# Reordered splits in the second attention's units 0, 5, 6 and 7, and the last row sums of the first attention on VectorE

### Which function is being tuned?

```
# layer 0 attention: 32 heads of 32, 8 key-value heads, rmsnorm on the queries' input
scores = q k^T / sqrt(32);  attn = softmax(scores);  out = attn v;  x += out wo^T
# layer 0 feed-forward: dense 1024x1024 with bias, plus top-2 of 8 rank-16 experts
# layer 1 attention: keys and values come from [context, latents], 1024 + 512 rows
q = latents @ Wq                    # 32 heads of 128
k, v = [context; latents] @ Wk, Wv  # 4 key-value heads of 128
attn = softmax(q k^T / sqrt(128));  out = attn v;  x += out @ Wo
# layer 1 feed-forward: 64 rank-8 experts, top 16, on the core's own 128 rows
```

### What was edited?

- First attention: the second pair of group 6 is added on VectorE, not GpSimd. In group 7, VectorE adds exponentials 0 and 1 and then exponential 2 of each head; only exponential 3 goes straight through the ones matmul. The matmuls over these sums stand at steps 3 and 15 of group 7, before at 5 and 13.
- Unit 0 of the second attention: one query tile of unit 2 goes from chunk 4 to chunk 0, one exponential of unit 1 from chunk 11 to chunk 10, two key pieces from chunks 9 and 10 to chunks 8 and 9, and the splits of five weight tiles to later places.
- Units 5, 6 and 7: weight tiles are split up to four chunks earlier; the remainder of unit 5's values is taken one chunk earlier; unit 6's scaled values stay in their PSUM bank, from where both parts of the split read them.

```diff
@@ -69,7 +69,7 @@
 
 def q_slots(u):
 
-    return (1, 2, 3, 4) if u > 0 else (1, 4, 7, 9)
+    return (1, 2, 3, 4) if u > 0 else (-1, 0, 7, 9)
 
 
 def qt_slot(u):
@@ -98,7 +98,7 @@
 
 
 LATE_PART = {62: 10, 63: 9, 64: 11, 65: 12, 66: 13, 67: 5, 68: 2, 69: 0, 70: 1, 71: 3}
-LATE_AT1 = {52: 67, 53: 68, 54: 70, 55: 72, 60: 84, 61: 85, 62: 88, 63: 90, 64: 92, 65: 94}
+LATE_AT1 = {12: 3, 13: 4, 14: 5, 15: 6, 52: 67, 53: 68, 54: 69, 55: 71, 56: 76, 57: 78, 58: 80, 59: 81, 60: 83, 61: 84, 62: 88, 63: 90, 64: 92, 65: 94}
 
 
 def raw_slot(w):
@@ -390,6 +390,7 @@
         rb0_landed = sem("rb0_landed")
         pair_added = sem("pair_added")
         pair_used = sem("pair_used")
+        last_added = sem("last_added")
         act0_done = sem("act0_done")
         s_ready = sem("s_ready")
         mx_done = sem("mx_done")
@@ -503,7 +504,7 @@
 
 
         def direct0(g, u):
-            return g == KV0 - 1 and u >= 2
+            return g == KV0 - 1 and u == UT - 1
 
         def item0(g, k):
             return (g * NI0 + k)
@@ -587,12 +588,15 @@
             return 6 * (h - 1) + p + 1
 
 
-        K_PIECES = {7: 0, 9: 1, 10: 2}
+        def values_of(u):
+
+            return ps[:, pv_bank(u), :] if u == NU - 2 else act[:, u % 2, :]
 
         def piece_at(u, c):
             h, second = divmod(u, UH)
-            if second == 0 and h + 1 < KV1 and c in K_PIECES:
-                return h + 1, K_PIECES[c]
+            k_pieces = {7: 0, 9: 1, 10: 2} if u > 0 else {7: 0, 8: 1, 9: 2}
+            if second == 0 and h + 1 < KV1 and c in k_pieces:
+                return h + 1, k_pieces[c]
             if second == UH - 1 and h + 1 < KV1 and c in (7, 11):
                 return h + 1, 3 + c // 4 - 1
             if second == 0 and h > 0 and c == 1:
@@ -1078,6 +1082,8 @@
 
             PAIR_AT, LATE_AT = 13, 5
 
+            LAST_LATE_AT, LAST_PAIR_AT = 3, 15
+
             wait_acc(A_Q0 + 6)
             for g in range(KV0):
                 for i in range(GT):
@@ -1091,9 +1097,9 @@
                         pv0(*((g, u - 1) if u > 0 else (g - 1, UT - 1)))
                     if g < KV0 - 1 and i == PAIR_AT:
                         pair_sums(g, 0)
-                    if g > 0 and i == LATE_AT:
+                    if g > 0 and i == (LATE_AT if g < KV0 - 1 else LAST_LATE_AT):
                         pair_sums(g - 1, 1)
-                    if g == KV0 - 1 and i == PAIR_AT:
+                    if g == KV0 - 1 and i == LAST_PAIR_AT:
                         pair_sums(g, 0)
             pv0(KV0 - 1, UT - 1)
 
@@ -1490,7 +1496,9 @@
                 if user >= 0:
                     row, head = divmod(user, R0)
                     sc.wait_ge(pv0_done, row + 1)
-                    if not direct0(*divmod(row, UT)):
+                    if row >= row_of(KV0 - 1, 0):
+                        sc.wait_ge(last_added, head + 1)
+                    else:
                         sc.wait_ge(pair_added, R0 * pair0(row // UT, row % UT // 2) + head + 1)
                 for i in range(2):
                     c = chunk0(g, j, u, i)
@@ -1603,7 +1611,7 @@
                 sc.wait_ge(act_done, u + 2)
                 if u >= 2:
                     sc.wait_ge(g_used, used(TILE_OF["wo", u - 2, 3]))
-                hi(ah[:, u % 2, :], act[:, u % 2, :]).then_inc(a_hi, 1)
+                hi(ah[:, u % 2, :], values_of(u)).then_inc(a_hi, 1)
 
             def piece_split(h, p):
                 sc.wait_ge(kv_landed[p], h * 16)
@@ -1631,21 +1639,24 @@
             q_split(1)
             exp1(0, 2)
             exp1(0, 3)
-            g_split(TILE1_W[11])
 
             for u in range(NU):
                 for c in range(C1):
                     n = chunk1(u, c)
-                    if c % 3 == 2 and u + 1 < NU:
+                    if u + 1 < NU and (c in (2, 5, 8, 10) if u == 0 else c % 3 == 2):
                         exp1(u + 1, c // 3)
+                    if u == 0 and c == 2:
+                        g_split(TILE1_W[11])
                     p_split(n, TB1[c % NPT], ph1, c % PT1, PT1)
+                    if u == 0 and piece_at(u, c):
+                        piece_split(*piece_at(u, c))
                     if u + 2 < NU and c == qt_slot(u) - 1:
                         copy_q(u + 2)
                     if u + 2 < NU and c == qt_slot(u):
                         q_split(u + 2)
                     if u > 0 and c == (2 if u == NU - 2 else 4):
                         out1_split(u - 1)
-                    if piece_at(u, c):
+                    if u > 0 and piece_at(u, c):
                         piece_split(*piece_at(u, c))
                     for w in range(G_L1 + NPRE, NG):
                         if SPLIT_AT[w] == n:
@@ -1738,7 +1749,7 @@
             for g in range(KV0):
                 if g < KV0 - 1:
                     add_pair(g, 0)
-                if g < KV0 - 1:
+                if g < KV0 - 2:
                     add_pair(g, 1)
                 if g > 0:
                     scale0(g - 1)
@@ -1941,11 +1952,22 @@
                         stream0(ahead0(g, i))
                     if 0 < g < KV0 - 1 and i == GT - 1:
                         invert0(g - 1)
+            v.wait_ge(pair_used, pair0(KV0 - 2, 1))
+            v.sem_inc(dve_steps, 1)
+            for j in range(R0):
+                v.wait_ge(exp0_done, chunk0(KV0 - 2, j, 3, 1) + 4)
+                v.tensor_tensor(esum[:, j, :], room0(KV0 - 2, j, 2), room0(KV0 - 2, j, 3), ALU.add).then_inc(pair_added, 1)
+
             v.wait_ge(pair_used, pair0(KV0 - 1, 0))
             v.sem_inc(dve_steps, 1)
             for j in range(R0):
                 v.wait_ge(exp0_done, chunk0(KV0 - 1, j, 1, 1) + 4)
-                v.tensor_tensor(esum[:, j, :], room0(KV0 - 1, j, 0), room0(KV0 - 1, j, 1), ALU.add).then_inc(pair_added, 1)
+                v.tensor_tensor(esum[:, j, :], room0(KV0 - 1, j, 0), room0(KV0 - 1, j, 1), ALU.add).then_inc(last_added, 1)
+            for j in range(R0):
+                v.wait_ge(last_added, j + 1)
+                v.sem_inc(dve_steps, 1)
+                v.wait_ge(exp0_done, chunk0(KV0 - 1, j, 2, 1) + 4)
+                v.tensor_tensor(esum[:, j, :], esum[:, j, :], room0(KV0 - 1, j, 2), ALU.add).then_inc(pair_added, 1)
             invert0(KV0 - 2)
             for t in range(2):
                 a_split(t, X_WO0 + t)
@@ -2042,12 +2064,12 @@
             def scale_out1(u):
                 v.wait_ge(p_used, chunk1(u, C1 - 1) + (1 + NUSED))
                 v.wait_ge(rb1_landed, u * 16 + 16)
-                v.tensor_tensor(act[:, u % 2, :].rearrange("p (t n) -> p t n", t=TT), ps[:, pv_bank(u), :].rearrange("p (t n) -> p t n", t=TT),
+                v.tensor_tensor(values_of(u).rearrange("p (t n) -> p t n", t=TT), ps[:, pv_bank(u), :].rearrange("p (t n) -> p t n", t=TT),
                                 rb1.rearrange("p (n t) -> p t n", t=TT), ALU.mult).then_inc(act_done, 1)
 
             def out1_split(u):
                 v.wait_ge(a_hi, X_WO1 + u + 1)
-                lo(al[:, u % 2, :], act[:, u % 2, :], ah[:, u % 2, :]).then_inc(a_lo, 1)
+                lo(al[:, u % 2, :], values_of(u), ah[:, u % 2, :]).then_inc(a_lo, 1)
 
 
             def add_out1(u, k, bank):
@@ -2078,7 +2100,7 @@
                     p_split(n, TB1[c % NPT], pl1, ph1, c % PT1)
                     if u > 0 and c == 0:
                         scale_out1(u - 1)
-                    if u > 0 and c == (3 if u == NU - 2 else 5):
+                    if u > 0 and c == (2 if u == NU - 2 else 5):
                         out1_split(u - 1)
 
             u = (NU - 1) % 2
```

### What does the profiler show before the change?

The page is one execution under the profiler, slowest core; times in us unless marked ns, Lnnn a source line. Parts: engine busy times, 40 slices in busy tenths (PEclk is TensorE's granted clock), DMA queues, the critical chain, the costliest instruction groups (busy, mean ns, idle before and its releaser), DMA issues.

```text
span 884.3 us, 11811 instructions; the slowest of 8 cores (876.2 to 884.3 us)
## 1 busy us (share of the span) xinstructions
PE 858.5 (97%) x4382; PEld 649.2 (73%) x4382; DVE 450.8 (51%) x705; ACT 440.6 (50%) x715; POOL 483.2 (55%) x236
## 2 busy tenths in 40 slices
PE   6999999999999999999999999999999999999987
PEld 5998775555555436888788888887788888887775
DVE  2445786777677524770502503035555554555555
ACT  3252265666666673411411123358676776765741
POOL 4734365767677642523544223865275775773664
PEclk9899999999999999999999999989999999999999
DMA  7676222112211005532332125575445646643371
GB/s 189 200 176 157 82 79 56 27 45 68 68 45 30 12 18 166 179 107 72 119 96 72 49 81 160 171 231 129 146 134 164 179 128 168 180 119 96 99 169 55
DMA packets 71978, 99.94 MB, mean 113 GB/s; under 512 B 19904, under 2 KB 35520, under 8 KB 71904
## 3 DMA queue, kind: packets, MB, share of 16 engines
q1 hardware_dynamic: 71920, 99.18, 40.1%
HBM read 85.24 MB, written 7.62 MB: 105 GB/s over the span
## 4 chain that ended last, share of the span: by engine, by line
PE 86%; SPq 3%; ACT 3%; issue 3%; DMA 2%; POOL 2%; DVE 2%; ACTq 0%; DVEq 0%; POOLq 0%
PE ps L894 19%; PE ps L896 18%; PE ps L895 18%; PE ps L1035 7%; PE ps L1000 7%; PE ps L1056 6%; PE ps L1024 3%; PE ps L1074 3%; SPq L695 2%; ACT e L1599 1%; PE ps L958 1%; POOL esum L1728 1%; DMA craw<-in_ctxT_dram 1%; DMA graw<-in_wq_dram 1%; DMA x<-in_wo_dram 1%
## 5 line engine op out<-in xcount | busy, mean ns | idle before, releaser
L1683 POOL TENSOR_TENSOR gl<-graw,gh 128x1024 fp32r<-128x1024 f32 (+1 forms) x69 | 139.5, 2025 | 215.2 <-ACT gh L1405 214.9
L1894 DVE TENSOR_REDUCE half<-ps 128x1 f32<-128x512 f32 x256 | 161.2, 684 | 57.2 <-PE ps L1000 56.7
L1405 ACT ACTIVATE gh<-graw 128x1024 fp32r<-128x1024 f32 (+1 forms) x69 | 62.8, 910 | 188.3 <-PE ps L896 174.6
L1498 ACT ACTIVATE ex<-ps 128x512 f32<-128x512 f32 x176 | 92.3, 609 | 49.8 <-PE ps L1035 48.8
L1000 PE MATMUL ps<-kp,qp 96*128 96x512 f32 x256 | 109.7, 428 | 0.1
L1035 PE MATMUL ps<-qp,kp 98*128 98x512 f32 x256 | 102.7, 420 | 0.6 <-ACT ex L1498 0.6
L1815 DVE TENSOR_TENSOR pl<-ps,ph 128x512 fp32r<-128x512 f32 x96 | 65.3, 685 | 66.0 <-ACT ph L1405 66.0
L1000 PEld LDWEIGHTS ps<-kp,qp 96*128 96x128 f32 x256 | 79.2, 309 | 18.1 <-DVE half L1894 6.1
L1405 ACT ACTIVATE ph<-ps 128x512 fp32r<-128x512 f32 x96 | 56.9, 598 | 69.7 <-PE ps L1024 55.0
L2030 DVE TENSOR_REDUCE nmax<-ps 128x1 f32<-128x1536 f32 x32 | 56.3, 1758 | 53.4 <-PE ps L896 53.2
L1035 PEld LDWEIGHTS ps<-qp,kp 98*128 98x128 f32 x256 | 48.7, 193 | 42.1 <-issue 21.0
(11 more groups left out here) (306 smaller groups left out, 2057.0 us busy)
## 6 DMA issues: line engine op xcount, KB each, us to landing
graw<-in_wo_dram SPq DMA_DIRECT2D x24, 512.0 KB, 4.4
graw<-in_wq_dram SPq DMA_DIRECT2D x22, 512.0 KB, 5.0
craw<-in_ctxT_dram SPq DMA_DIRECT2D x15, 512.0 KB, 4.3
graw<-in_w_kv_dram SPq DMA_DIRECT2D x24, 256.0 KB, 2.7
x<-in_wq_dram SPq DMA_DIRECT2D x9, 512.0 KB, 4.1
graw_more<-in_wq_dram SPq DMA_DIRECT2D x9, 512.0 KB, 4.5
qp<-qh SPq DMA_DIRECT2D x64, 64.0 KB, 2.0
graw<-in_wbase_dram SPq DMA_DIRECT2D x8, 512.0 KB, 3.5
```

The source lines that it names most:

```text
L1405: return sc.activation(o, i, ACT.Copy, scale=scale)
L1498: sc.activation(room0(g, j, u)[:, i * T:(i + 1) * T], ps[:, st_bank(c), :], ACT.Exp).then_inc(exp0_done, 1)
L1683: return po.tensor_tensor(o, i, h.bitcast(F32), ALU.subtract)
L1894: v.tensor_reduce(half0[:, g % 2, j, t, half:half + 1], ps[:, item_bank(g, k), :], X, ALU.max).then_inc(mx0_done, 1)
```

### How long did it take before?

| | before |
|---|---|
| time, median of 2 runs | 890.5 us (888.22 to 892.78) |
| the profiled execution: its own time | 886.18 us |
| the profiled execution: span of the slowest core | 884.3 us (cores 876.2 to 884.3) |
| granted TensorE clock, mean of each core | 0.987 to 0.998 |
| TensorE matmul busy | 858.5 us (97%) |
| VectorE, ScalarE, GpSimd busy | 450.8, 440.6, 483.2 us |
| share of TensorE in the chain that ended last | 86% |

### What happened to the run time?

Run time went down by 0.85%.

The kernel after takes 880.46 us, median of 11 runs, the kernel before 887.62 us, median of 10 runs on the same chip. The ratio of after to before is 0.9915, with a 95% interval of 0.9898 to 0.9932: 0.85% of 887.62 us, or 7.5 us less (6.0 to 9.1 us), within 2% and clear of the noise. The medians count every run, one of each kernel in a slower state of the chip (963.42 and 916.32 us) included, and the ratio leaves these two out.

A forecast was written before the change was run, and what follows sets the result against it. TensorE was taken as the bound, its matmuls filling 97% of the span. First attention 2.6 us plus second attention 3.2 us (4.1 us less new waits) gives 5.8 us off 890.5 us: 884.7 us, range 878.5 to 890.5 us.

The forecast's parts named there:

- First attention: 2.6 us forecast: End of first attention: one direct ones-matmul block (about 1.7 us) and the 0.94 us wait for GpSimd's sum go, together 2.6 us.
- Units 5 and 6: 0.8 us forecast: Second attention, units 5 and 6: the earlier splits and the earlier output remainder return 0.8 us.
- Unit 7: 1.0 us forecast from the cheaper remainder: Unit 7: output remainder read from PSUM costs VectorE about 0.7 us, not 1.65 us, saving another 1.0 us of waits.
- Unit 0: 2.3 us forecast: Unit 0: query tile fills a gap, one exponential and two key pieces come earlier, returning 2.3 of 2.9 us of waits.
- The allowance: Second attention: some of the 4.1 us turns into new waits one step on, so 3.2 us was taken.
- the second attention's 4.1 us: Sum of the second attention's terms: 2.3 us in unit 0, 0.8 us in units 5 and 6, 1.0 us in unit 7.
- The way it could have ended slower: Key pieces, splits and exponential crowd ScalarE's and GpSimd's queues; late value tiles hold TensorE in units 0 and 6: 894 us.

### Why was the prediction right, and where it missed?

The forecast was 884.7 us, from 890.5 us less 5.8 us, with 878.5 to 890.5 us as the range. Measured were 880.46 us, and 7.5 us (6.0 to 9.1 us) less than the kernel before by the ratio.

**Main cause.** The kernel is faster because TensorE, which has work for 97% of the time, lost 6.6 us of matmuls and waits in the three stretches that were changed: 2.5 us at the end of the first attention, 0.7 us in unit 0 of the second and 3.4 us in units 1 to 7, all of that in units 6 and 7. With the first attention's part alone, that attention took 218.6 us instead of 221.1 us and the second attention its old time. With unit 6's values put back into SBUF alone, units 1 to 7 took 1.2 us more than in the full change, with the old places of the tile splits alone 1.8 us more, with both 2.3 us more. What then remained of the gain, 1.1 us, is the output remainder of unit 5, taken one chunk earlier.

**First attention: 2.6 us forecast, 2.5 us measured.** One block of ones matmuls, about 1.7 us from start to start, and the wait of 0.94 us for GpSimd's sums were to go; both went, and this stretch fell by 2.2 to 2.7 us on every core. The extra adds on VectorE cost nothing, as they end 1.45 us before they are read.

**Units 5 and 6: 0.8 us forecast, 0.85 us measured.** Unit 5's output remainder, taken one chunk earlier, ends TensorE's wait of 0.79 us for it. From chunk 6 of unit 6 on, the median core is 0.85 us ahead. The forecast named the earlier tile splits as a second source of this gain, and they are not: with their old places put back the median core was 1.1 us ahead at that chunk, so here they cost 0.25 us, and the remainder alone gains 1.1 us.

**Unit 7: 1.0 us forecast from the cheaper remainder, about 2.5 us measured.** With unit 6's values written to SBUF again, the rest of the change in place, 1.2 us came back. But the forecast counted on 1.0 us from the PSUM read by itself, and with the tile splits at their old places it saved only 0.5 us in the mean and 0.1 us on the median core. Its price was also luck: 1.65 us was the mean of 16 remainders, of which six of the seven in this attention took 0.68 us already; the one in unit 7 took 1.03 to 2.56 us, by core.

The step that missed is what the forecast left out. It gave the earlier tile splits nothing of unit 7, though with their old places put back 1.8 us were lost in the mean, 1.6 us on the median core: 0.8 us by chunk 6 on every core, the rest mostly at a tile of the last weights. In the kernel before, ScalarE idled for tiles that had not landed on all eight cores in unit 7, while value parts stood behind them. On core 5 the wait for one of them is passed on to TensorE in full:

```profile
838.65 1.06 ACT L1405 ACTIVATE q1h<-x 128x1024 fp32r<-128x1024 f32 x1 [1.27 <-DMA x<-in_wo_dram]
...
840.97 0.50 PE L894 MATMUL ps<-ph,v1h 128*128 128x512 f32 x1 [1.27 <-DVE pl L1815]
```

The chain from split to freed place to transfer to the next split was not followed.

**Unit 0: 2.3 us forecast, 0.7 us measured.** This term was over-sized by 1.6 us, more than any other. The three old waits (1.05, 0.40 and 1.42 us) went as forecast, and others took their place: 0.87 us for an exponential behind a split that now stands just ahead of it (with that split moved behind it, the wait was gone on every core), 0.67 to 0.94 us at the start of unit 1, and 0 to 0.99 us, by core, for an exponential behind a key piece. At the start of unit 1 of the kernel after, on core 7, the last exponential runs on ScalarE from 628.54 us, ahead of the query's high part at 630.54 us; VectorE takes its remainder from 631.30 to 631.98 us, and the scores start at 632.08 us. That the query split is what they wait for is read from the trace, not tested. With tile 11's split put back ahead of the unit, the third wait was gone on all cores and the unit took 25.4 us on each.

**The allowance.** For new waits 0.9 us were taken off the second attention's 4.1 us. It gained 4.1 us: unit 0 gave 1.6 us less than its term and unit 7 about 1.5 us more, so the two misses cancel, which is luck, and the sum was nearer than its terms. Some 0.2 us of the gain in the mean is the clock that core 5 of the kernel before lost in unit 7 and no core of the kernel after did. The larger part of the distance between 884.7 and 880.46 us is the base: the two runs known then had a median of 890.5 us, ten runs have 887.62 us.

**The way it could have ended slower.** Late tiles and exponentials crowding ScalarE's queue in unit 0 were named as the danger, with 894 us. The mechanism is real: with one split moved one chunk later still, TensorE waited 0.93 to 2.55 us for one exponential in unit 0, and the unit took 27.1 us in the mean, more than the 26.4 us of the kernel before. That excess is from three cores whose granted clock fell to its lower level after the wait (0.51 over 3.4 us on one of them); the other five took 26.1 us. In the change itself unit 0 fell short of its forecast gain by 1.6 us and no more.

### What carries over to other kernels?

Where engines work through in-order lists, a freed gap is not a gain until the next item that TensorE needs is traced through its own list: moving a filler or a split only moves the wait if something dear, or something that waits for a transfer, stands just ahead. Follow a split also to what it frees, since the transfer behind it starts late when it is late, and that shows some chunks later and on some cores only. Where two edits act on one stretch, put each back alone and then both: here each was worth more beside the other than without it. And look at single instructions before taking a group's mean as a price.

### What did the runs show of the hardware?

VectorE's subtraction with both operands in SBUF takes 0.68 us for 128x512 when GpSimd is idle (six of the seven times in the second attention before, on every core), and 1.03 to 2.56 us the seventh time, in unit 7. The kernel before, core 5, timeline:

```profile
840.47 2.37 POOL L1683 TENSOR_TENSOR q1l<-x,q1h 128x1024 fp32r<-128x1024 f32 x1
840.83 2.56 DVE L1815 TENSOR_TENSOR al<-act,ah 128x512 fp32r<-128x512 f32 x1
...
842.80 2.81 POOL L1683 TENSOR_TENSOR k1l<-graw_more,k1h 128x1024 fp32r<-128x1024 f32 x1
```

GpSimd's subtraction ends at 842.84 us and VectorE's at 843.39 us, 0.55 us behind it; with unit 6's values put back into SBUF it was 834.63 and 835.18 us, again 0.55 us. On all eight cores of the kernel before it was 0.55 or 0.56 us, though VectorE's began between 0.36 and 1.90 us after GpSimd's. So VectorE doesn't run slower, it stands until GpSimd is about done. GpSimd's next subtraction, issued meanwhile, takes 2.81 and 2.84 us, not 2.40 us. With one operand in PSUM it takes 0.68 us beside the same work of GpSimd, on all eight cores. The Trainium skill, page "SBUF — State Buffer", section "Who interferes with whom", states this rule: a VectorE instruction with two SBUF inputs contends with a GpSimd instruction that reads SBUF, over a pair of ports that is held as an exclusive lock, and the order of issue decides who blocks; one with at most one SBUF input, outside the modes that use both ports, does not contend. The trace agrees, with 1.03 to 2.56 us against 0.68 us.

A long wait of TensorE can be followed by a loss of clock that costs as much again. The granted clock fell from the upper to the lower of its two levels (2.4 and 1.2 GHz) soon after such waits: on one core of the kernel before in unit 7 (waits of 1.27 and 1.68 us), on one core each with the first attention's part alone (1.49 us), with the old places of the tile splits (2.16 us) and with both parts put back (2.02 and 0.98 us), and on three cores with one split of unit 0 moved later (1.82 to 2.55 us). Matmuls of 512 columns then stood 0.43 us apart instead of 0.23 us, which cost about 1.7 us, and about twice that with both parts put back. The wait of 1.42 us at the start of unit 1, on all cores of the kernel before, was followed by none. In the kernel after, whose longest wait in units 0 to 7 is 0.99 us, the clock stayed at its upper level there on all cores. That the waits bring the clock down is read from the traces, not tested.
